# Counting a graph's edges with one-hot matmuls: runs of two edge tiles and two buffer places, in place of four and four

## The chip, the cores and the metric

One Trainium2 chip, of which the kernel uses one core. The metric is the device time of one execution in microseconds (us). TensorE (PE) multiplies, VectorE (DVE) and ScalarE (ACT) work elementwise, GpSimd (POOL) prepares weights here, SyncE (SP) issues transfers. The engines run their own instruction lists and meet at semaphores alone.

## The reference, cut to what matters

Two graph networks over 1250 nodes of 768 features and 20000 edges, sorted by destination, with a self-loop added to each node. The kernel never gathers along edges: it builds a dense matrix of how often node `j` points to node `i`, and turns every later sum over edges into a product with it.

```python
_o = jnp.argsort(dst, stable=True)          # edges arrive sorted by destination
src = src[_o]; dst = dst[_o]                # 20000 each, values 0 to 1249
...
loops = jnp.arange(N, dtype=edge_index.dtype)
src = jnp.concatenate([edge_index[0], loops])
dst = jnp.concatenate([edge_index[1], loops])
x1 = jax.nn.relu(x @ W_ah + b_ah)
xs = [jax.nn.relu(gat_conv(x1, src, dst, W, a_s, a_d, b)) for ...]   # 3 attention layers
node_emb = jnp.concatenate(xs, axis=1)
return jax.nn.relu(node_emb @ W_out + b_out)
# then a layernorm, a second network of two attention layers, a layernorm
```

Inside an attention layer the edges serve for a maximum, a sum of weights and a weighted sum of rows, each grouped by `dst`.

## The kernel before

The program is a sequence of stages, with a barrier of all engines between two of them. The first stage, `counts_and_x1`, makes the count matrix and, woven into it, `x1 = relu(x W_ah + b)`. Everything after it (a projection, the aggregation of layer 0, and so on up to the last layernorm) starts only when the first stage has ended, and uses nothing of its buffers for edges.

Nodes come in 10 tiles of `T` = 125. Edges come in **edge tiles** of 125, and `RUN` edge tiles that follow one another are a **run** (4 edge tiles, 500 edges; `ER` = 40 runs). The edges are loaded with one run per partition, turned by TensorE so that each edge tile is a column (`edge_col`, L236), and the least and the greatest destination of each run are taken (L233, L234). From these DVE works out, for each of the 10 node tiles, the first run that meets it and how many do (L242 to L249, into `range_i`). A run on the border of two node tiles is visited for both.

For a node tile `t`, three engines then run the same hardware loop (`Fori`) over its runs. For each edge tile `h` of the run:

- DVE waits for `hot_free` (that this place is free), and makes `src_hot[:, h, :]`, 125 edges by 1250 nodes, 1 where the node is the edge's source (L264). For the first half of the edge tiles of a run (`BY_DVE` = 2 of 4) it also makes `dst_hot[:, h, :]`, 125 by 125, for the destination (L266). Then it raises `hot_ready`.
- ACT makes `dst_hot` for the other half (`BY_ACT` = 2 of 4): a square of the difference into `apart` (L329), and `relu(1 - square)` after a wait for `hot_free` (L334), and raises `dst_ready`.
- PE waits for both, multiplies `dst_hot` by `src_hot` in three matmuls of 418, 416 and 416 columns (L428), adding up in PSUM (`p_count`), and raises `hot_free` with the third.

The places are numbered by `h`, so `RUN` is also the number of places that go round: the wait for edge tile number `n` (counted over all node tiles) asks that edge tile `n - RUN` has been multiplied.

After the loop of a node tile, ACT copies the row of counts out (L342), PE turns it (L441), and pieces of the product for `x1` are laid between the loops (L457, L471). DVE makes a mask out of the row (L272), rests for the split of `x` (L281, L288) and sums for later weights (L544). POOL splits `W_ah` at the start (L220, L222). All of this is the order of each engine's list, written out by hand in the loops over `b`.

Of the kernel before, what the change touches and what calls it, by code (L numbers as in the profile page):

```python
# [17 lines left out]
T = 125  # L18
NT = N // T
KD = D // 128  # L20
RUN = 4
ER = E // (RUN * T)
SLOPE = 0.2
EPS = 1e-5
# [79 lines left out]
def counts_and_x1(nc, core, src, dst, x, w_ah, b_ah, w_gat, a_gat):  # L104
# [4 lines left out]
    with ExitStack() as ctx:  # L109
        sb, pb, sem = core.tools(ctx)  # L110
        dst_ends = sb("dst_ends", [ER, 2], F32)
        edge_col = sb("edge_col", [T, 2, RUN, 2 * ER], F32)

# [7 lines left out]
        node_no = sb("node_no", [T, N], I16)  # L121
        src_hot = sb("src_hot", [T, RUN, N], BF16)
        dst_hot = sb("dst_hot", [T, RUN, T], BF16)
        BY_DVE = RUN // 2
        BY_ACT = RUN - BY_DVE
        apart = sb("dst_apart", [T, BY_ACT, T], BF16)
# [2240 lines left out]
```

How the kernel before makes its waits and increments, by code:

```python
def wait_apart(eng, sem, value):  # L75
    eng.wait_ge(sem, value)
    eng.sem_inc(waits_done[0], 1)
# [17 lines left out]
    def __call__(self, ins):  # L97
        self.n += 1
        ins.then_inc(self.sem, 1)
        self.eng.wait_ge(self.sem, self.n)
# [83 lines left out]
        @block.sync  # L184
        def _(sp):
            sp.dma_start(edge_i[:, 0, :], src.rearrange("(p e) -> p e", e=RUN * T)).then_inc(edges_in, 16)
            sp.dma_start(edge_i[:, 1, :], dst.rearrange("(p e) -> p e", e=RUN * T)).then_inc(edges_in, 16)
            dma_in_two(sp, x_in[:], rows_of(x)[:, 0:2, :], x_loaded)
            sp.dma_start(bias[:], b_ah).then_inc(bias_in, 16)
            for k in range(KD):
                if k >= 2:
                    sp.wait_ge(w_split, 2 * (k - 1))
                sp.dma_start(w_raw[:, k % 2, :], w_ah[k * 128:(k + 1) * 128, :]).then_inc(w_in[k % 2], 16)
            for b in range(1, NB):
                sp.wait_ge(x_turned, 3 * b)
                dma_in_two(sp, x_in[:], rows_of(x)[:, 2 * b:2 * b + 2, :], x_loaded)
# [1 line left out]
        @block.gpsimd  # L200
# [3 lines left out]
            pool.iota(run_no_i[:], [[1, ER]], base=0, channel_multiplier=0).then_inc(consts, 1)  # L204
            pool.memset(later[:], 1.0).then_inc(later_ready, 1)
            pool.wait_ge(later_ready, 1)
            pool.affine_select(out=later[:], in_=later[:], compare_op=ALU.is_gt, fill=0.0, base=0,
# [19 lines left out]
        @block.vector  # L227
# [1 line left out]
            v = nc.vector  # L229
            step = Chain(dve, steps)
            dve.wait_ge(edges_in, 32)
            step(v.tensor_copy(edge_f, edge_i))
```

## Time and profile before

| | |
|---|---|
| median of 3 runs | 2026.57 us (2025.38 to 2027.65) |
| the profiled execution: its time | 2024.48 us |
| its span, first to last instruction | 2022.8 us |
[...]
| PE busy | 1839.7 us (91%) |
| DVE busy | 1446.6 us (72%) |
| ACT busy | 1022.3 us (51%) |
| POOL busy | 135.5 us (7%) |
| first stage | from 0 to about 244 us of the span |

[...]

### The profile page before, as it was taken

The page shows a single profiled execution, that of the slowest core. Times are in us where ns is not written, and L with a number is a line of the kernel's source. Part 1 is how long each engine was busy: PE and PEld are TensorE (multiplying, and loading weights), DVE is VectorE, ACT ScalarE, POOL GpSimd, SP SyncE. Part 2 cuts the span into 40 slices and gives each one's busy share as a digit, 9 for nine tenths or more (in the row PEclk, how much of TensorE's full clock was granted, in tenths as well). Part 3 has the DMA queues.
Part 4 walks back from the last instruction along what each step waited for, and adds up shares of the span by engine and source line. Part 5 has one row for each costly group of instructions (what it writes and reads, how often), then busy time and mean ns, then how long its engine had stood idle before and what let it go on. Part 6 is the DMA issues. An engine that isn't in the chain of part 4 may idle for free. (4 is left out here: it accounts for less than half of the span.)

```text
span 2022.8 us, 30487 instructions
## 1 busy us (share of the span) xinstructions
PE 1839.7 (91%) x11278; PEld 1768.4 (87%) x11278; DVE 1446.6 (72%) x2470; ACT 1022.3 (51%) x1621; POOL 135.5 (7%) x131
## 2 busy tenths in 40 slices
PE   6998899994999999986999899969999995999898
PEld 5777699994999999985999789969999995999898
DVE  6877669996988988954555339547888885346756
ACT  3555421215798898854121322247788883232533
POOL 5110022200000000000100011100000000000000
PEclk9999899996999999997999899979999997999889
DMA  4221244335274436508544646462442405645302
GB/s 120 62 64 51 66 139 134 104 89 143 75 190 99 117 86 142 140 14 229 183 151 126 161 137 186 139 178 67 130 136 68 131 31 158 173 107 130 104 9 77
DMA packets 182075, 234.76 MB, mean 116 GB/s; under 512 B 76203, under 2 KB 155139, under 8 KB 181692
## 3 DMA queue, kind: packets, MB, share of 16 engines
q1 hardware_dynamic: 173957, 205.36, 36.8%
q0 software_dynamic: 7216, 24.91, 4.2%
q10 hardware_dynamic: 768, 2.70, 0.4%
q8 instruction: 86, 1.41, 0.3%
q14 instruction: 48, 0.39, 0.1%
HBM read 167.89 MB, written 65.03 MB: 115 GB/s over the span
## 5 line engine op out<-in xcount | busy, mean ns | idle before, releaser
L1007 PE MATMUL p_o<-h_in,p 125*125 125x193 f32 x2400 | 398.9, 328 | 25.4 <-DVE p L966 20.9
L1007 PEld LDWEIGHTS p_o<-h_in,p 125*125 125x125 f32 x2400 | 392.9, 188 | 28.5 <-DMA h_in<-h_rows 21.2
L923 ACT ACTIVATE e<-uv,col 125x1250 f32<-125x1250 f32 x240 | 299.2, 1346 | 18.1 <-DMA uv<-uv_rows 14.9
L1566 PE MATMUL p_o<-p_hi,h_parts 125*128 125x416 f32 (+1 forms) x960 | 282.6, 355 | 25.6 <-DVE p_lo L1500 19.4
L1566 PEld LDWEIGHTS p_o<-p_hi,h_parts 125*128 125x128 f32 x960 | 181.7, 189 | 31.8 <-issue 19.6
L961 DVE TENSOR_TENSOR e<-e 125x1250 f32<-125x1250 f32 x120 | 174.3, 1452 | 30.6 <-ACT e L923 30.5
L688 DVE CUSTOM_DVE_ANT_0 max_junk<-src_row,G 125x1250 bf16<-125x1250 f32 x120 | 180.9, 1576 | 8.9 <-DMA src_row<-score_rows 8.2
L775 PE MATMUL p_h<-pw_hi,x1T 128*125 128x384 f32 x720 | 186.1, 339 | 0.0
L966 DVE SCALAR_TENSOR_TENSOR p<-e,CT 125x1250 f32<-125x1250 f32 x120 | 175.3, 1461 | 4.2
L1303 PE MATMUL p_h<-pw_hi,x2T 128*125 128x256 f32 x960 | 174.9, 284 | 0.0
L1566 PE MATMUL p_o<-p_lo,h_parts 125*128 125x416 f32 (+1 forms) x480 | 169.8, 354 | 0.0
L1303 PEld LDWEIGHTS p_h<-pw_hi,x2T 128*125 128x125 f32 x960 | 148.5, 188 | 0.0
L1786 PE MATMUL p_y<-fw_hi,f_hi 128*125 128x384 f32 x360 | 123.7, 344 | 18.5 <-DVE fw_lo L1722 18.5
L1458 ACT ACTIVATE e<-uv,col 125x416 f32<-125x416 f32 (+1 forms) x240 | 139.6, 629 | 0.0
L2014 PE MATMUL p_y<-fw_hi,f_hi 128*125 128x386 f32 x320 | 111.6, 349 | 28.3 <-DVE f_lo L1918 28.3
L1303 PE MATMUL p_h<-pw_lo,x2T 128*125 128x256 f32 x480 | 135.8, 283 | 0.0
L428 PE MATMUL p_count<-src_hot,dst_hot 125*125 125x416 bf16 (+1 forms) x588 | 116.6, 359 | 21.0 <-DVE dst_hot L266 20.0
L775 PEld LDWEIGHTS p_h<-pw_hi,x1T 128*125 128x125 f32 x720 | 130.9, 187 | 0.1
L428 PEld LDWEIGHTS p_count<-src_hot,dst_hot 125*125 125x125 bf16 x588 | 81.3, 144 | 56.6 <-DVE dst_hot L266 27.1
L1786 PE MATMUL p_y<-fw_lo,f_hi 128*125 128x384 f32 x360 | 122.8, 341 | 0.0
L1786 PE MATMUL p_y<-fw_hi,f_lo 128*125 128x384 f32 x360 | 122.5, 340 | 0.0
L775 PE MATMUL p_h<-pw_lo,x1T 128*125 128x384 f32 x360 | 122.1, 339 | 0.0
(245 smaller groups left out, 3491.5 us busy)
## 6 DMA issues: line engine op xcount, KB each, us to landing
f_raw<-turned SPq DMA_DIRECT2D x40, 500.0 KB
h_rows<-h_out SPq DMA_DIRECT2D x32, 560.0 KB
h_parts<-h_rows SPq DMA_DIRECT2D x40, 448.0 KB
uv<-uv_rows SPq DMA_DIRECT2D x24, 546.9 KB
turned<-out_f SPq DMA_DIRECT2D x18, 625.0 KB
G<-turned SPq DMA_DIRECT2D x20, 562.5 KB
h_rows<-h_out SPq DMA_DIRECT2D x24, 424.4 KB
h_in<-h_rows SPq DMA_DIRECT2D x24, 424.4 KB
```

The source lines that it names most:

```text
L428: last = nc.tensor.matmul(p_count[:, i, 0:w], dst_hot[:, h, :], src_hot[:, h, a:a + w], start=False, stop=False, skip_group_check=True)
L688: v.tensor_tensor_reduce(out=junk[:, t % 2, :], in0=src_row[:, h % 2, :], in1=G[:, t, :], scale=1.0, scalar=NO_EDGE, op0=ALU.add, op1=ALU.max,
L775: last = nc.tensor.matmul(p_h[:, (u * NT + t) % 4, 0:width], xp[:, k, at], wp[:, u, k, :], start=(k == 0 and n == 0), stop=(k == KD - 1 an ...
L923: last = a.activation(e[:, g % RING, kind, :], uv[:, hh, kind, :], ACT.Exp, bias=col_src[kind][:, bass.ds(i * 2 + hh, 1), s])
L961: v.tensor_tensor(e[:, g % RING, 0, :], e[:, g % RING, 0, :], e[:, g % RING, 1, :], ALU.max).then_inc(more_ready, 1)
L966: v.scalar_tensor_tensor(p[:, g % RING, :], e[:, g % RING, 0, :], 1.0, CT[:, s, :], ALU.min, ALU.mult).then_inc(p_ready, 1)
L1007: last = nc.tensor.matmul(p_o[:, b, n * 256:n * 256 + C0 + 1], p[:, g % RING, d * T:(d + 1) * T], h_in[:, hh, s, 0:C0 + 1], start=(s == 0 ...
L1303: last = nc.tensor.matmul(p_h[:, n % 4, 0:HALF1], xp[:, k, at], wp[:, q % 2, k, :], start=(k == 0 and j == 0), stop=(k == KD - 1 and j == 2))
L1458: last = a.activation(e[:, g % RING, kind, 0:w], uv[:, i % 2, kind, at:at + w], ACT.Exp, bias=col_src[kind][:, i, s:s + 1])
L1566: last = nc.tensor.matmul(p_o[:, bank(n, c), 0:w], h[:, s, kind, cols].bitcast(F32R), pp[:, g % RING, 0:w], start=(s == 0 and j == 0), sto ...
L1786: last = nc.tensor.matmul(p_y[:, t % 2, half, 0:CW], fp[:, kh, kk, :], wp[:, k, cols], start=(k == 0 and n == 0), stop=(k == KO - 1 and n ...
L2014: last = nc.tensor.matmul(p_y[:, t % 2, 0:CW + 2], fp[:, kh, kk, :], wp[:, k, :], start=(k == 0 and n == 0), stop=(k == K - 1 and n == 2))
```

## The change

One constant. `RUN` goes from 4 to 2, and with it all that is derived from it: `ER` is 80 runs of 250 edges in place of 40 of 500, `BY_DVE` and `BY_ACT` are 1 and 1 in place of 2 and 2, `src_hot` and `dst_hot` have two places in place of four, `apart` one in place of two, and the wait for `hot_free` of edge tile `n` asks for edge tile `n - 2`.

```diff
--- before.py
+++ after.py
@@ -18,7 +18,7 @@
 T = 125
 NT = N // T
 KD = D // 128
-RUN = 4
+RUN = 2
 ER = E // (RUN * T)
 SLOPE = 0.2
 EPS = 1e-5
```

How many runs meet each node tile follows from the sorted `dst` of the inputs. Before: 4, 5, 5, 5, 5, 5, 6, 5, 5, 4, in sum 49 visits or 196 edge tiles. With runs of two: 8, 9, 9, 9, 9, 9, 10, 9, 9, 8, in sum 89 visits or 178 edge tiles.

On DVE, in the body of the loop over runs of a node tile (L259 is the loop itself, L262 the arithmetic of the wait's value, ISA an instruction of the sequencer that sets registers), before and after:

```order
 L264 ISA
 L264 TENSOR_SCALAR src_hot<-node_no,edge_col 125x1250
-L266 ISA
-L266 TENSOR_SCALAR dst_hot<-node_no,edge_col 125x125
-L262 REGISTER_ALU
-L264 ISA
-L264 TENSOR_SCALAR src_hot<-node_no,edge_col 125x1250
-L262 REGISTER_ALU
-L264 ISA
-L264 TENSOR_SCALAR src_hot<-node_no,edge_col 125x1250
 L259 REGISTER_ALU
 L259 COMPARE_AND_BRANCH
```

Each turn of the loop now issues two `src_hot` and one `dst_hot` in place of four and two; their proportion stays.

On PE, the body of the same loop after the change, with its waits (before, it had two edge tiles of the first form and two of the second):

```order
L428 MATMUL p_count<-src_hot,dst_hot 125x418 [waits hot_ready_2]
L428 MATMUL p_count<-src_hot,dst_hot 125x416 x2
L424 REGISTER_ALU
L426 REGISTER_ALU [waits hot_ready_2]
L428 MATMUL p_count<-src_hot,dst_hot 125x418 [waits dst_ready_2]
L428 MATMUL p_count<-src_hot,dst_hot 125x416 x2
L422 REGISTER_ALU
L422 COMPARE_AND_BRANCH
```

The first edge tile of a run waits for DVE alone, the second for DVE's `src_hot` and ACT's `dst_hot`. No instruction moved past another.

Ahead of the loops, on DVE, the edges lie in 80 partitions of 2 x 250 in place of 40 of 2 x 500:

```order
-L232 CAST count_row<-x_f 40x1000
-L233 TENSOR_REDUCE dst_ends<-count_row 40x1
-L234 TENSOR_REDUCE dst_ends<-count_row 40x1
-L236 COPY edge_col<-p_turn 125x8x40
+L232 CAST count_row<-x_f 80x500
+L233 TENSOR_REDUCE dst_ends<-count_row 80x1
+L234 TENSOR_REDUCE dst_ends<-count_row 80x1
+L236 COPY edge_col<-p_turn 125x4x80
```

The same instructions remain, with half the elements in a partition for the first three; PE turns the edges with 4 matmuls at L400 in place of 8.

## Rows read from the trace of the kernel before

**Rows 1.** The page: span, busy engines, PE's busy tenths in 40 slices
```profile
span 2022.8 us, 30487 instructions
PE 1839.7 (91%) x11278; PEld 1768.4 (87%) x11278; DVE 1446.6 (72%) x2470; ACT 1022.3 (51%) x1621; POOL 135.5 (7%) x131
...
PE   6998899994999999986999899969999995999898
```

**Rows 2.** Groups by form, 16 to 240 us: count | busy us, mean ns | idle before
```profile
L428 PE MATMUL p_count<-src_hot,dst_hot 125*125 125x416 bf16 x392 | 107.1, 356 | 0.0
L264 DVE TENSOR_SCALAR src_hot<-node_no,edge_col 125x1250 bf16<-125x1250 int16 x196 | 102.2, 554 | 14.3 <-issue 11.7 <-PE p_count L428 2.5
...
L428 PE MATMUL p_count<-src_hot,dst_hot 125*125 125x418 bf16 x196 | 71.5, 365 | 21.0 <-DVE dst_hot L266 20.0 <-ACT dst_hot L334 0.9
...
L334 ACT ACTIVATE dst_hot<-dst_apart,one_col 125x125 bf16<-125x125 bf16 x98 | 37.8, 397 | 35.6 <-PE p_count L428 31.0
L329 ACT ACTIVATE dst_apart<-node_no,edge_col 125x125 bf16<-125x125 int16 x98 | 33.8, 393 | 10.3 <-issue 7.6 <-ACT dst_hot L334 1.6
```

**Rows 3.** Timeline of DVE, third node tile: start us, length us, instruction
```profile
64.18 0.55 DVE L264 TENSOR_SCALAR src_hot<-node_no,edge_col 125x1250 bf16<-125x1250 int16 x1 [1.42 <-issue]
64.64 0.25 DVE L266 TENSOR_SCALAR dst_hot<-node_no,edge_col 125x125 bf16<-125x125 int16 x1
64.80 0.54 DVE L264 TENSOR_SCALAR src_hot<-node_no,edge_col 125x1250 bf16<-125x1250 int16 x1
65.26 0.25 DVE L266 TENSOR_SCALAR dst_hot<-node_no,edge_col 125x125 bf16<-125x125 int16 x1
...
66.78 0.25 DVE L266 TENSOR_SCALAR dst_hot<-node_no,edge_col 125x125 bf16<-125x125 int16 x1
```

**Rows 4.** Timeline of PE, the third node tile's 60 matmuls
```profile
64.94 11.00 PE L428 MATMUL p_count<-src_hot,dst_hot 125*125 125x418 bf16 x60 [2.03 <-DVE dst_hot L266]
```

**Rows 5.** Timeline, one edge tile that PE waited for (second node tile)
```profile
41.80 0.25 DVE L266 TENSOR_SCALAR dst_hot<-node_no,edge_col 125x125 bf16<-125x125 int16 x1
...
42.10 0.75 PE L428 MATMUL p_count<-src_hot,dst_hot 125*125 125x418 bf16 x3 [0.82 <-DVE dst_hot L266]
```

**Rows 6.** Timeline, windows at 110.0 and 110.6 us: DVE waits for a place
```profile
109.73 0.90 PE L428 MATMUL p_count<-src_hot,dst_hot 125*125 125x416 bf16 x2
...
110.78 0.55 DVE L264 TENSOR_SCALAR src_hot<-node_no,edge_col 125x1250 bf16<-125x1250 int16 x1 [0.32 <-PE p_count L428]
```

**Rows 7.** Timeline, windows at 88.0 and 88.3 us: ACT waits for a place
```profile
87.81 0.51 PE L428 MATMUL p_count<-src_hot,dst_hot 125*125 125x416 bf16 x2
...
88.36 0.40 ACT L334 ACTIVATE dst_hot<-dst_apart,one_col 125x125 bf16<-125x125 bf16 x1
```

**Rows 8.** Timeline ahead of the first loop
```profile
3.52 2.58 DVE L232 CAST count_row<-x_f 40x1000 f32<-40x1000 int32 x1 [3.52 <-DMA x_f<-in_dst]
6.13 0.67 DVE L233 TENSOR_REDUCE dst_ends<-count_row 40x1 f32<-40x500 f32 x1
...
7.65 1.87 PE L400 MATMUL p_turn<-ident,count_row 40*125 40x40 f32 x8 [7.65 <-DVE dst_ends L234]
...
10.60 0.25 DVE L242 TENSOR_SCALAR meets<-p_turn,tile_lo 10x40 f32<-10x40 f32 x1
...
18.99 0.55 DVE L264 TENSOR_SCALAR src_hot<-node_no,edge_col 125x1250 bf16<-125x1250 int16 x1 [1.83 <-issue]
```

**Rows 9.** Timeline, the first node tile: DVE, POOL and PE
```profile
19.61 1.11 DVE L264 TENSOR_SCALAR src_hot<-node_no,edge_col 125x1250 bf16<-125x1250 int16 x1
...
22.98 1.67 POOL L222 TENSOR_TENSOR w_lo<-G,w_hi 128x768 fp32r<-128x768 f32 x1
...
25.11 7.50 PE L428 MATMUL p_count<-src_hot,dst_hot 125*125 125x418 bf16 x39 [0.44 <-ACT dst_hot L334]
```

**Rows 10.** Windows: length, busy us of PE, PEld, DVE, ACT, POOL, granted clock, DMA
```profile
62.00:67.00 5.00, 2.80 (x14) 1.72 (x15) 3.58 (x11) 3.71 (x11) 0.00 (x0) 1.00 0.01 3
105.00:108.00 3.00, 0.97 (x6) 0.33 (x3) 1.58 (x4) 2.82 (x8) 0.00 (x0) 0.96 0.00 0
108.00:111.00 3.00, 2.71 (x8) 1.90 (x9) 2.69 (x9) 1.10 (x4) 0.00 (x0) 0.50 0.00 0
```

## The prediction

> **What bounds the kernel now.** I read the page first [rows 1]. PE is busy for 91% of the span, but this is an average over stages that a barrier parts, so it says nothing of a change in the first of them. The slices show that stage as the first five digits, where PE is not dense. All of it ends in PE work that waits for the counting loops, and the next stage starts behind a barrier, so a microsecond that the loops gain or lose is a microsecond of the kernel.
>
> Then I read the groups of the stage [rows 2]. The counting is 588 matmuls, three for each of 196 edge tiles, and 196 `src_hot` of DVE. PE idled 21.0 us ahead of them, nearly all of it for DVE's `dst_hot`, DVE only 2.5 us for a place that PE had not freed. The two halves of the loop are balanced, and the reader should see from the timeline how exactly. On DVE the first run of a node tile goes `src_hot` at 64.18, `dst_hot` 64.64, `src_hot` 64.80, `dst_hot` 65.26, and the next run's first `dst_hot` is at 66.78, that is 2.14 us after 64.64 [rows 3]. So DVE alone needs 2.14 us a run of four, 0.536 us an edge tile: 0.46 for each `src_hot` and 0.16 more for each second one's `dst_hot`. PE did 60 matmuls in 11.00 us [rows 4], of which the last 0.34 us is the last one's own record (the mean, with the slow ones in it, is 356 ns [rows 2]): 10.7 us over 60 is 0.178 us each, 0.53 us an edge tile. Both run at the same pace, and four places hide the way from one to the other and back.
>
> **What the change does, part by part.**
>
> *Fewer edge tiles.* 49 visits of four are 196 edge tiles, 89 visits of two are 178. If the pace stayed at 0.536 us, 18 fewer would give back 9.6 us.
>
> *Ahead of the loops.* The cast of 1000 elements a partition took 2.58 us, the two reductions over 500 took 0.67 each, and eight transposes with the two behind them start 0.21 us apart [rows 8]. Half the elements in each save 1.3 us of the cast and at most 0.33 each of the reductions (I take 0.55 for both), four transposes fewer save 0.84. Five small operations on `meets`, of 0.25 us for 40 columns or near it, get 80 columns; I charge 0.3 us for all. Net a gain of 2.4 us. Its bounds are 0 (if something that comes later, such as the rows of `x`, is what starts the first loop) and 2.9.
>
> *Two places in place of four.* This is the term that decides. Edge tile `n` can't be written before edge tile `n - 2` has been multiplied. The round of one place is a chain across two engines, and each link has a row:
>
> 1. `src_hot` starts at 0. The `dst_hot` behind it starts 0.46 later and takes 0.25, so it ends at 0.71 [rows 3].
> 2. PE starts on it 0.05 later (41.80 + 0.25 is 42.05, PE's first matmul is at 42.10) [rows 5]. Now 0.76.
> 3. Three matmuls that PE has waited for last 0.75 us from the first start to the last end [rows 5]: three starts 0.18 to 0.23 apart and 0.34 for the last to leave the array. Places are freed by that end. Now 1.51.
> 4. DVE's next `src_hot` starts 0.15 us after the end (109.73 + 0.90 is 110.63, DVE starts at 110.78) [rows 6]; the wait sits on a sequencer's instruction that sets registers, ahead of the operation. Now 1.66; I take 1.67.
>
> In that round both places are used once, so a run of two takes 1.67 us, 0.83 us an edge tile in place of 0.536. The second place must keep up: its `src_hot` starts at 0.62 and ends at 1.16, PE can take it when its first three matmuls are issued (about 0.54 us after 0.76 plus 0.05 for the weight load that it had to wait for, 1.35), it is freed at 1.35 + 0.36 + 0.34 = 2.05, and the next `src_hot` of that place may start at 2.20, while DVE would get to it at 1.67 + 0.62 = 2.29. So the second place is just not the bound. Nor is ACT: it starts 0.04 us after a place is freed (87.81 + 0.51 is 88.32, ACT at 88.36) and needs 0.40 [rows 7], so its `dst_hot` is ready at 2.05 + 0.44 = 2.49, and PE wants it at 1.67 + 1.35 = 3.02. What of the loops' branches and registers stands in DVE's and PE's sequencers lies beside these waits. A bound from below is 1.57 us (each step at its shortest, and no registers set between), one from above 1.80 us (if PE's second edge tile starts late by its own two waits and the branch, and DVE's second place becomes the bound).
>
> Queued behind the waiting instruction on DVE is the rest of its list: the rests of `x`, the mask, the sums for weights. PE waits for the first of these after each loop, as before. Nothing covers a longer loop: the pieces for `x1` come after it in PE's list, not beside it.
>
> *The sum.* A loop over `r` runs takes, from DVE's first start to PE's last end: before 2.144 r + 1.05 (third node tile: 64.18 to 64.94 + 11.00 = 75.94, which is 11.76 for 5 runs [rows 3, 4]), after 1.67 (r - 1) + 2.05. Over ten node tiles: before 49 x 2.144 + 10.5 = 115.6 us; after 79 x 1.67 + 20.5 = 152.4 us. That is 36.9 us more, and it has the 18 edge tiles fewer in it. The gain of 2.4 us ahead of the loops comes off.
>
> Two things run differently from these formulas, and I take them as nearly equal on both sides. While POOL splits `W_ah`, until 22.98 + 1.67 = 24.65 us, DVE's operations take up to twice their time (`src_hot` 1.11 us), so the first loop ended at 25.11 + 7.50 = 32.6 us, 4.0 us later than by the formula [rows 9]; after the change I estimate 4.3. And some of the loops begin at 1.2 GHz: the clock was at 0.50 from 108 us, after PE had been busy for 0.97 of 3.00 us, and eight matmuls started in 2.71 us, 0.34 apart in place of 0.178 [rows 10], which cost 1.3 us. A loop that waits anyway would lose less of it each time, about 0.8, but perhaps more often. Together 0.0 to 0.6; I take none.
>
> So 36.9 - 2.4 = **34.5 us slower**. The profiled execution took 2024.5 us, 2.1 under the median of the runs shown; the same sum on the median gives 2026.6 + 34.5 = 2061.
>
> [...] Whether PE keeps its clock through a loop with a gap in each round is shown by no row. What is shown: the clock stayed at 1.00 from 62 to 67 us with PE busy for 2.80 of 5.00 us, and was at 0.50 from 108 to 111 after 0.97 busy in 3.00 [rows 10]. In the changed loop PE would be busy 1.28 us (0.53 + 0.75) of 1.67, that is 77%, above the first of these, so I let it keep 2.4 GHz. [...]
>
> **The rivals.**
>
> *The pace holds, and fewer edge tiles win.* If the way between the engines were hidden with two places as it is with four, only 178 edge tiles at 0.536 us and the shorter start would be left: 9.6 + 2.4 = 12 us faster, 2015. For it speaks that DVE waited for a place for only 2.5 us in all [rows 2]; against it that this was with four places, that DVE's own 0.71 and PE's 0.75 are in series for one place, and that they alone are 1.46 us, while the point at which the change breaks even is a round of (115.6 + 2.4 - 20.5) / 79 = 1.23 us. I give it 4%.
>
> *The clock goes too.* At 1.2 GHz matmuls of 416 columns start 0.34 us apart [rows 10], and two of them took 0.90 us, so the last record is 0.55 [rows 6]. The first place's round becomes 0.76 + 0.69 for two starts + 0.55 for the last to leave + 0.15 = 2.16 us, 0.5 more a run: 79 x 0.5 is 40 us if all loops ran so, 20 if half did. 2081 to 2101. Against it: in such a loop PE would be busy nearly all the time, and out of a stretch like that (108 to 111) the clock came back in the profile. 9%.
>
> *The change is hidden.* The stage might end by something else, such as POOL's transfers of weights, which wait for DVE; then the time stays at 2026. Nothing in the rows shows such a cover, since ahead of PE's counting no releaser but DVE, ACT and issue stands [rows 2]. 2%.
>
> *The likeliest*, a round of 1.57 to 1.80 us, 85%: 79 x (-0.10 to +0.13) is -8 to +10 us around 2061, and with the unsure start (-0.5 to +2.4) and clock about 2052 to 2074.
>
> **How the numbers follow.** 85% of the chance lies in 2052 to 2074 with soft edges; the range of 2048 to 2077 takes in a shorter chain than I can see and a little of the clock's loss, and leaves out the rest of both rivals. About 0.2%, or 4 us, is what a measurement of this kernel can tell from no change. Faster by more than that only in the first rival, 0.04; the same 0.02; slower 0.94.
>
> **What the profile after would show.** `src_hot` on DVE would now stand behind idle time that ends by PE `p_count`, some 0.5 us a run or 40 us in all; 178 of them, and 534 matmuls. A loop of 9 runs would take 15.4 us from DVE's first start. First loop starting about 2.4 us earlier. ACT's operations keep their length. Stages after the first keep theirs. I would be wrong if DVE's `src_hot` came less than 0.7 us after the former one in the mean, if PE's matmuls in the loops stood at 0.55 us in place of 0.34 (the clock), or if the second place, not the first, was what each round waited for.

## The result, and the profile after

| | before | after |
|---|---|---|
| median of 4 runs each | 2025.97 us (2023.06 to 2027.65) | 2060.28 us (2057.58 to 2063.92) |
| ratio | | 1.0172, 95% interval 1.0151 to 1.0193 |
| the profiled execution: time, span | 2024.48 us, 2022.8 us | 2063.92 us, 2062.2 us |

The change costs 34.3 us. The prediction was 2061 us.

The page of the kernel after, its head and PE's busy tenths in 40 slices, as in [rows 1]:

```profile
span 2062.2 us, 30467 instructions
...
PE 1853.4 (90%) x11220; PEld 1751.2 (85%) x11220; DVE 1446.3 (70%) x2443; ACT 1023.3 (50%) x1603; POOL 136.7 (7%) x131
...
PE   6888889994999999995999899969999995999898
```

PE's share fell by one point only, and DVE did as much work as before in 27 instructions fewer. The page alone shows a kernel that grew by 39 us of span and hardly anything else. The first stage now fills almost five and a half slices of 51.6 us; the first stands at 6 of 10, the others at 8.

Groups by form in the first stage of the kernel after, from 14 to 275 us, as in [rows 2] (count, busy us, mean ns, idle before and what ended it):

```profile
L428 PE MATMUL p_count<-src_hot,dst_hot 125*125 125x416 bf16 x356 | 101.5, 369 | 0.0
L264 DVE TENSOR_SCALAR src_hot<-node_no,edge_col 125x1250 bf16<-125x1250 int16 x178 | 98.5, 554 | 56.5 <-PE p_count L428 43.0 <-issue 12.2
...
L428 PE MATMUL p_count<-src_hot,dst_hot 125*125 125x418 bf16 x178 | 72.0, 404 | 42.1 <-DVE dst_hot L266 37.0 <-ACT dst_hot L334 2.3 <-DVE src_hot L264 1.7
...
L334 ACT ACTIVATE dst_hot<-dst_apart,one_col 125x125 bf16<-125x125 bf16 x89 | 35.5, 399 | 66.2 <-PE p_count L428 65.0
```

An operation costs what it did (554 ns a `src_hot`, 399 against 397 ns an ACT `dst_hot`). What grew is idle time, and on both sides at once: DVE waited 43.0 us for PE to free a place (2.5 before), PE 42.1 us for one-hots (21.0 before). Two engines waiting for each other in turn is what too few places would give; the runs with two and three places in the old loop, below, say whether it is that.

The timeline of DVE within a loop of the kernel after, as in [rows 3] (start us, length us, instruction, idle before it):

```profile
99.45 1.09 DVE L264 TENSOR_SCALAR src_hot<-node_no,edge_col 125x1250 bf16<-125x1250 int16 x2 [0.43 <-PE p_count L428]
100.46 0.25 DVE L266 TENSOR_SCALAR dst_hot<-node_no,edge_col 125x125 bf16<-125x125 int16 x1
101.02 1.20 DVE L264 TENSOR_SCALAR src_hot<-node_no,edge_col 125x1250 bf16<-125x1250 int16 x2 [0.31 <-PE p_count L428]
102.13 0.25 DVE L266 TENSOR_SCALAR dst_hot<-node_no,edge_col 125x125 bf16<-125x125 int16 x1
102.59 0.55 DVE L264 TENSOR_SCALAR src_hot<-node_no,edge_col 125x1250 bf16<-125x1250 int16 x1 [0.21 <-PE p_count L428]
103.35 0.55 DVE L264 TENSOR_SCALAR src_hot<-node_no,edge_col 125x1250 bf16<-125x1250 int16 x1 [0.21 <-PE p_count L428]
103.81 0.25 DVE L266 TENSOR_SCALAR dst_hot<-node_no,edge_col 125x125 bf16<-125x125 int16 x1
...
110.05 0.55 DVE L264 TENSOR_SCALAR src_hot<-node_no,edge_col 125x1250 bf16<-125x1250 int16 x1 [0.51 <-PE p_count L428]
110.51 0.25 DVE L266 TENSOR_SCALAR dst_hot<-node_no,edge_col 125x125 bf16<-125x125 int16 x1
110.67 0.54 DVE L264 TENSOR_SCALAR src_hot<-node_no,edge_col 125x1250 bf16<-125x1250 int16 x1
```

From one `dst_hot` to the next it is 1.67 us (100.46 to 102.13) and 1.68 us (102.13 to 103.81). The prediction had 1.67. Early in the loop both `src_hot` of a turn wait. The wait for the second place shrinks turn by turn (0.43, 0.31 and 0.21 us ahead of the `src_hot` at 99.45, 101.02 and 102.59) and the wait for the first grows by as much (0.21 us at 103.35), until only the first place is waited for (0.51 us at 110.05, none at 110.67). PE's timeline there, as in [rows 4], where 60 matmuls ran without a pause:

```profile
100.13 1.38 PE L428 MATMUL p_count<-src_hot,dst_hot 125*125 125x418 bf16 x6 [0.30 <-DVE src_hot L264]
101.70 3.52 PE L428 MATMUL p_count<-src_hot,dst_hot 125*125 125x418 bf16 x13 [0.19 <-DVE src_hot L264]
```

The second row takes in several turns, since their pauses of about 0.1 us are not shown.

Measured over all loops, from DVE's first `src_hot` of a node tile to the end of PE's last matmul of it, before and after, in us:

```
before 13.63 12.19 11.77 12.21 13.06 13.32 15.46 11.77 13.20  9.85  sum 126.5
after  17.19 15.85 16.23 15.47 16.45 16.56 18.06 16.12 16.41 14.19  sum 162.5
```

That is 36.0 us more in the loops (36.9 by the formula). The last product for `x1` in the stage ended at 276.5 us, where before it ended at 241.2: 35.3 us later. The remaining 4 us of the difference between the two profiled executions lie after the stage, in code that the change leaves alone; it is no more than two executions of one kernel differ by.

The start of the kernel after, as in [rows 8] and [rows 9]:

```profile
3.24 2.07 POOL L210 MEMSET band<- 125x2375 bf16 x1
3.40 2.48 DVE L232 CAST count_row<-x_f 80x500 f32<-80x500 int32 x1 [3.40 <-DMA x_f<-in_dst]
5.91 0.41 DVE L233 TENSOR_REDUCE dst_ends<-count_row 80x1 f32<-80x250 f32 x1
...
6.91 1.10 PE L400 MATMUL p_turn<-ident,count_row 80*125 80x80 f32 x4 [6.91 <-DVE dst_ends L234]
...
9.26 1.54 POOL L222 TENSOR_TENSOR w_lo<-G,w_hi 128x768 fp32r<-128x768 f32 x1
9.78 1.12 DVE L244 SCALAR_TENSOR_TENSOR meets<-run_no_i,meets 10x80 f32<-10x80 int32 x1
10.93 0.74 DVE L245 SCALAR_TENSOR_TENSOR meets<-run_no_i,meets 10x80 f32<-10x80 int32 x1
...
13.08 0.18 DVE L251 CAST range_i<-p_turn 1x30 int32<-1x30 f32 x1 [0.48 <-PE p_turn L410]
...
18.92 0.55 DVE L264 TENSOR_SCALAR src_hot<-node_no,edge_col 125x1250 bf16<-125x1250 int16 x1 [1.84 <-issue]
```

The first loop starts at 18.92 us, not 2.4 us ahead of the former 18.99. The reductions and the transposes did get shorter (0.67 to 0.41, 1.87 to 1.10), but the cast of half as many elements took 2.48 us in place of 2.58, and the two small operations at L244 and L245, over 80 columns in place of 40, took 1.12 and 0.74 us in place of 0.46 and 0.19.

Two stretches of loops of the kernel after, as in [rows 10] (length, then busy us of PE, PEld, DVE, ACT, POOL, then the granted clock, DMA):

```profile
99.80:112.00 12.20, 10.22 (x48) 5.16 (x47) 9.52 (x29) 5.61 (x14) 0.00 (x0) 1.00 0.00 0
...
154.50:165.00 10.50, 8.89 (x41) 4.37 (x40) 8.42 (x25) 4.40 (x11) 0.00 (x0) 1.00 0.00 0
```

PE is busy for 84% of them, with a gap in every turn, and the granted clock stays at 1.00, full speed. In the last turns of a loop PE is busy for 1.28 us of 1.67, the 77% of the prediction, and the clock stays at 1.00 there too. What the clock did do is fall to 0.50 at the head of six loops (four before), for 3.4 us each time. The rival in which it is low through the loops did not come about here.

### The profile page after: what moved, and what is told of

The parts are those of the page before. It is cut to its first block and busy times, and to the rows that moved or that the text cites. A ratio compares the mean times of both kernels' runs of the same rounds, so it can differ in the third digit from the quotient of the medians.

```text
span 2062.2 us, 30467 instructions
## 1 busy us (share of the span) xinstructions
PE 1853.4 (90%) x11220; PEld 1751.2 (85%) x11220; DVE 1446.3 (70%) x2443; ACT 1023.3 (50%) x1603; POOL 136.7 (7%) x131
## 5 line engine op out<-in xcount | busy, mean ns | idle before, releaser
L428 PE MATMUL p_count<-src_hot,dst_hot 125*125 125x418 bf16 x534 | 130.9, 381 | 42.1 <-DVE dst_hot L266 37.0
L428 PEld LDWEIGHTS p_count<-src_hot,dst_hot 125*125 125x125 bf16 x534 | 65.1, 147 | 108.2 <-DVE dst_hot L266 72.3
L264 DVE TENSOR_SCALAR src_hot<-node_no,edge_col 125x1250 bf16<-125x1250 int16 x178 | 98.5, 554 | 56.5 <-PE p_count L428 43.0
```

Source lines behind the costliest of these rows:

```text
L428: last = nc.tensor.matmul(p_count[:, i, 0:w], dst_hot[:, h, :], src_hot[:, h, a:a + w], start=False, stop=False, skip_group_check=True)
```

## The experiments

**The theory** is the chain of the prediction: with two places the round of a place (one-hots, handover, three matmuls, handover back) sets the pace, 1.67 us for each two edge tiles. **The rival** is that the shape of the loop does it: half as many edge tiles in a turn means branches, register arithmetic and waits twice as often for the same work. A third question is where the gain at the start went. All kernels of a group ran on one chip beside runs of the kernel before; each ratio is against those.

### Places alone, the loop as it was

Two kernels keep `RUN = 4`, its 196 edge tiles and its loop, and only wait as if there were two, or three, places (`K` = 2 or 3):

```diff
-dve.wait_ge(hot_free, (before + j) * RUN + (h + 1))
+dve.wait_ge(hot_free, (before + j) * RUN + (h + 1 + RUN - K))
...
-act.wait_ge(hot_free, (before + j) * RUN + (BY_DVE + h + 1))
+act.wait_ge(hot_free, (before + j) * RUN + (BY_DVE + h + 1 + RUN - K))
```

Two places:

> Runs of four edge tiles and four places as before, but DVE and ACT wait for the edge tile two back in place of four back. Only the distance changes; 196 edge tiles remain. Theory (the round of a place sets the pace): with two back, a run of four takes about 3.17 us (two rounds: 0.71 for the one-hots with dst_hot, 0.05, 0.75, 0.15, and one without DVE's dst_hot, 1.5 in all) in place of 2.144, the last edge tile of a loop ends 3.63 us after the last run's start; the ten loops sum to 39 x 3.17 + 36.3 = 160 us against 115.6, so about 44 us slower than before, 2070 us. Rival (the small runs themselves cost: twice as many turns of the loops, branches and registers of the sequencers): no change from before, 2026 us, since the loops have four edge tiles a turn.

Measured: 2067.91 us against 2024.21, ratio 1.0218 (1.0193 to 1.0244), 43.7 us more. DVE's group in the stage, and two of its `src_hot` one run of four apart:

```profile
L264 DVE TENSOR_SCALAR src_hot<-node_no,edge_col 125x1250 bf16<-125x1250 int16 x196 | 109.4, 559 | 51.5 <-PE p_count L428 36.7 <-issue 11.7
```
```profile
100.91 0.55 DVE L264 TENSOR_SCALAR src_hot<-node_no,edge_col 125x1250 bf16<-125x1250 int16 x1 [0.46 <-PE p_count L428]
...
104.16 0.55 DVE L264 TENSOR_SCALAR src_hot<-node_no,edge_col 125x1250 bf16<-125x1250 int16 x1 [0.42 <-PE p_count L428]
```

A run of four takes 3.25 us, 0.81 an edge tile: two rounds of a place, one of 1.66 us with DVE's `dst_hot` in it and one of 1.59 without. The shape of the loop is the old one, and the whole cost is there. Two places are enough to explain the change.

Three places:

> Runs of four and four places, DVE and ACT wait for the edge tile three back. Theory: a round of 1.54 to 1.66 us over three edge tiles is 0.51 to 0.55 us, hardly above the 0.536 us that DVE and PE need anyway, so 0 to 3 us slower than before, 2026 to 2029 us: the cost lies between two and three places, not spread over all. Rival (each place less costs its share): half of what two back costs, some 20 us, 2048 us.

Measured: 2025.54 us, ratio 1.0009 (0.9993 to 1.0025). DVE's group:

```profile
L264 DVE TENSOR_SCALAR src_hot<-node_no,edge_col 125x1250 bf16<-125x1250 int16 x196 | 104.7, 553 | 19.7 <-issue 11.7 <-PE p_count L428 6.2
```

The times can't tell the cost of three places from zero, but their interval reaches up to 5 us, and the profile has a small cost: DVE waits 6.2 us for places in place of 2.5, and the loops of the one profiled execution add up to 132.6 us in place of 126.5, with the clock low at the head of four loops in both. So nearly all of the 44 us, though perhaps not the last 5, lies between two and three places.

### The new loop with four places

If the places are the cost, runs of two with four places should keep the 18 edge tiles saved and lose the rest. The place is chosen by the parity of the turn:

```diff
+PLACES = 4
-src_hot = sb("src_hot", [T, RUN, N], BF16)
+src_hot = sb("src_hot", [T, PLACES, N], BF16)
...
+to = bass.ds((before + j) % 2 * RUN + h, 1)
-hot = v.tensor_scalar(src_hot[:, h, :], node_no[:], edge_col[:, 0, h, at], ...)
+hot = v.tensor_scalar(src_hot[:, to, :], node_no[:], edge_col[:, 0, h, at], ...)
...
-last = nc.tensor.matmul(p_count[:, i, 0:w], dst_hot[:, h, :], src_hot[:, h, a:a + w], ...)
+last = nc.tensor.matmul(p_count[:, i, 0:w], dst_hot[:, to, :], src_hot[:, to, a:a + w], ...)
```

> Runs of two as in the changed kernel, but four places that go round, picked by the parity of the run's number in a register (each matmul and one-hot now has its address from a register). Theory: DVE waits no more, the pace is 0.536 us an edge tile again and 178 of them are left: 178 x 0.536 + 10.5 = 105.9 us of loops against 115.6 before, so 10 us faster than before, 2016 us, less what the addresses in registers cost PE. Rival (small runs cost by their turns of the loops): slower than before, near 2060 us.

Measured: 2067.43 us, ratio 1.0202 (1.0177 to 1.0226). This missed by 51 us: four places, and as slow as two. The weight loads of the loop and DVE's `src_hot` in the stage:

```profile
L432 PEld LDWEIGHTS p_count<-src_hot,dst_hot 125*125 x534 | 77.4, 148 | 102.6 <-issue 90.9
...
L266 DVE TENSOR_SCALAR src_hot<-node_no,edge_col 125x1250 int16 x178 | 99.2, 558 | 47.5 <-PE p_count L432 25.8 <-issue 19.5
```

And the timeline of PE in a loop:

```profile
107.32 1.41 PE L432 MATMUL p_count<-src_hot,dst_hot 125*125 x6 [0.18 <-issue]
109.05 1.45 PE L432 MATMUL p_count<-src_hot,dst_hot 125*125 x6 [0.32 <-issue]
```

A turn takes 1.73 us, but what PE waits for is "issue", 90.9 us of it ahead of the weight loads: for nothing that the profile shows of another engine. I took DVE's 25.8 us of waits for PE as following from PE's pace. My reading, which this run does not show by itself, was that an operand's address in a register costs PE time of its own that a constant address does not. The next kernels test that.

### Addresses in registers, on the loop of before

The first kernel puts the `src_hot` address of two of the three matmuls in a register whose value is always 0, and leaves all else (four edge tiles in a turn, four places) as it was:

```diff
+none = pe.value_load(range_i[0:1, 0, 0:1], min_val=0, max_val=(RUN - 1) * 1)
-last = nc.tensor.matmul(p_count[:, i, 0:w], dst_hot[:, h, :], src_hot[:, h, a:a + w], ...)
+last = nc.tensor.matmul(p_count[:, i, 0:w], dst_hot[:, h, :],
+                        src_hot[:, h, bass.ds(none * ((N - a - w) // 4) + a, w)], ...)
```

> The kernel before (runs of four, four places), with one thing of the four-place kernel of runs of two: two of the three matmuls of each edge tile have the address of src_hot from a register, whose value is always 0. So PE's waits move onto its sequencer and a register is set for each such matmul. First theory, after the run of two with four places came out at 2067 us: registers in the addresses bind PE's sequencer; from that kernel's trace an edge tile costs the sequencer some 0.55 us and the turn of a loop 0.47 more, which for four edge tiles is 2.67 us a turn in place of 2.144, 49 turns, 25 us slower than before, 2050 us. Rival theory: that kernel was slow because a turn of PE's loop with two edge tiles is too short to cover its branch, whatever the addresses; then with four edge tiles a turn there is nothing to pay, 2024 to 2028 us.

Measured: 2026.45 us against 2025.9, ratio 1.0006 (0.9991 to 1.0020). The 25 us of the first theory did not come: with four edge tiles in a turn, the cost of one such operand in two of three matmuls does not show in the time, though the weight loads idled 30.1 us for "issue" in place of 1.6.

### The new loop without places

Two more kernels take PE's data away from the chain. Their PE multiplies slices of a constant tile (`band`), so the counts are left out, and DVE and ACT never wait for a free place; what is left is the loop of two edge tiles with its branches and its waits for `hot_ready` and `dst_ready`:

```diff
-dve.wait_ge(hot_free, (before + j) * RUN + (h + 1))
+dve.wait_ge(hot_ready, (before + j) * RUN + (h + 1))
...
-act.wait_ge(hot_free, (before + j) * RUN + (BY_DVE + h + 1))
...
-last = nc.tensor.matmul(p_count[:, i, 0:w], dst_hot[:, h, :], src_hot[:, h, a:a + w], ...)
+last = nc.tensor.matmul(p_count[:, i, 0:w], band[:, h * T:h * T + T], band[:, h * T + a:h * T + a + w], ...)
```

> The changed kernel, but PE's matmuls of the loops read constants (two pieces of the band of ones and zeros) in place of the one-hots, and so does the small matmul behind each loop. The counts are then not those of the graph. DVE and ACT make the same one-hots, wait for no place (DVE waits for its own work two back), and PE waits for them as before. So a turn still has two edge tiles, with fixed addresses, and nothing goes back from PE. Theory (the way back from PE is the cost of the change, a turn of two edge tiles with fixed addresses is none): DVE's own pace, 1.07 us a turn, 178 x 0.536 + 10.5 = 105.9 us of loops, 10 us faster than before, 2015 us. Rival (turns of two are too short for PE's branch): a turn of 1.2 to 1.7 us, 2028 to 2060 us.

Measured: 2010.48 us against 2024.77, ratio 0.9939 (0.9920 to 0.9958), 14 us faster than before. Nine turns in PE's timeline, and DVE's group:

```profile
108.92 9.86 PE L428 MATMUL p_count<-band 125*125 125x418 bf16 x54 [2.04 <-DVE dst_hot L266]
```
```profile
L264 DVE TENSOR_SCALAR src_hot<-node_no,edge_col 125x1250 bf16<-125x1250 int16 x178 | 92.7, 556 | 12.3 <-issue 12.0 <-DVE src_hot L264 0.2
```

A turn of two edge tiles takes (9.86 - 0.34) / 9 = 1.06 us, the 0.178 us a matmul of before. So the shape of the loop costs nothing, and the rival falls. The 34 us are the cost of two places (44 us in the old loop), less what the 18 edge tiles fewer give back.

The second is the same with the addresses of both operands from registers, as in the kernel with four places:

```diff
-last = nc.tensor.matmul(..., band[:, h * T:h * T + T], band[:, h * T + a:h * T + a + w], ...)
+last = nc.tensor.matmul(..., band[:, bass.ds(((before + j) % 2 * RUN + h) * T, T)],
+                        band[:, bass.ds(((before + j) % 2 * RUN + h) * T + a, w)], ...)
```

> The same with both operands of every matmul of the loops addressed by a register, as in the four-place kernel of runs of two, and again no wait for a place. Theory (in that kernel PE's sequencer was the bound: two edge tiles of three register settings each, the waits on them, and the branch, 1.73 us a turn in its trace): 1.7 us a turn again with nothing to wait for, near 2065 us. Rival (it was still a wait for a place): the pace of DVE, 2015 us. In between would say that both had a part.

Measured: 2041.97 us, ratio 1.0087 (1.0068 to 1.0105), between the two expectations: 31.5 us slower than its twin with constant addresses, and 26 us less over before than the kernel with four places (17.2 against 43.2). Its weight loads in the timeline, one turn apart, and their group:

```profile
103.92 0.40 PEld L428 LDWEIGHTS p_count<-band 125*125 x3 [0.53 <-issue]
...
105.44 0.40 PEld L428 LDWEIGHTS p_count<-band 125*125 x3 [0.53 <-issue]
```
```profile
L428 PEld LDWEIGHTS p_count<-band 125*125 x534 | 78.0, 149 | 82.2 <-issue 67.9
```

With no place to wait for and the one-hots made as fast as in the twin, the addresses on PE alone make a turn last 1.52 us, where constant addresses give 1.06 (0.46 x 79 turns is 36 us, near the 31.5). That explains most of the miss: of the 1.73 us a turn in the kernel with four places, 1.52 come with the addresses on PE. The other 0.21 us are not explained: that kernel also takes the addresses of DVE's and ACT's one-hots from registers, which this one leaves out, and its PE reads the real one-hots; no run parts the two.

### One link of the chain shorter

The kernel after with two matmuls for each edge tile in place of three (it leaves out the sources from 834 on). The chain of the first place loses one start of a matmul:

```diff
-for i, (a, w) in enumerate(CH):
+for i, (a, w) in enumerate(CH[:2]):
```

> The changed kernel with the third of the three matmuls of each edge tile left out, so that edges whose source is node 834 or more are not counted (the rest of the program runs on with such counts). One link of the round shrinks by a matmul's start, 0.178 us. Theory: each of 79 rounds is 0.18 us shorter, 14 us faster than the changed kernel, 2046 us. Rival (DVE's or ACT's own work or branches set the pace of 1.67 us): no change from 2060 us.

Measured: 2049.38 us, ratio 1.0138 (1.0112 to 1.0165); 9 us less than the kernel after (25.2 over before, against 34.3), where 14 were expected. The loops add up to 149.6 us, 12.9 less than after. This is from the fastest of the five executions (2040.09 to 2053.93 us); the slower one was, the lower was its mean granted clock, from 0.953 down to 0.943. Timeline of DVE in a loop:

```profile
121.63 0.55 DVE L264 TENSOR_SCALAR src_hot<-node_no,edge_col 125x1250 bf16<-125x1250 int16 x1 [0.33 <-PE p_count L428]
...
123.13 0.55 DVE L264 TENSOR_SCALAR src_hot<-node_no,edge_col 125x1250 bf16<-125x1250 int16 x1 [0.33 <-PE p_count L428]
```

The round is 1.50 us, exactly one start of 0.17 to 0.18 us less than 1.67. PE's third matmul is thus a link of the chain, though PE is idle for 0.3 to 0.4 us of each turn. In two of its loops, the first and the seventh, the clock was low for 13.6 us on end; windows of the fully clocked sixth loop and of the seventh, and PE's timeline in the seventh:

```profile
152.00:155.00 3.00, 2.27 (x10) 0.76 (x8) 2.55 (x7) 1.60 (x4) 0.00 (x0) 1.00 0.00 0
...
170.00:183.00 13.00, 11.24 (x29) 4.76 (x28) 8.38 (x22) 5.61 (x14) 0.00 (x0) 0.50 0.00 0
```
```profile
172.26 1.65 PE L428 MATMUL p_count<-src_hot,dst_hot 125*125 125x418 bf16 x4 [0.23 <-DVE dst_hot L266]
174.14 1.65 PE L428 MATMUL p_count<-src_hot,dst_hot 125*125 125x418 bf16 x4 [0.23 <-DVE dst_hot L266]
```

At 0.50 a round takes 1.88 us in place of 1.50. So the prediction's second rival is real for a thinner loop. But the clock did not fall from the pauses within a turn: behind the first loop, in this kernel and in the kernel after, every fall came within 2.5 us of a loop's first matmul, and a loop whose clock was at 1.00 behind its head kept it to its end. What changed is how long the clock stayed down. Behind the first loop it was 3.4 us each time in the kernel after, and here 13.6, 6.8 twice and 3.4 us. Three matmuls are no safeguard: the kernel with four places and turns of 1.73 us had a stretch of 6.8 us too.

### ACT out of the chain

The kernel after with both `dst_hot` made by DVE (`BY_DVE = RUN`, ACT's two instructions gone). If ACT or the second place bounded the round, this would change it:

```diff
-BY_DVE = RUN // 2
+BY_DVE = RUN
```

> The changed kernel (runs of two, two places) with dst_hot of both edge tiles made by DVE, none by ACT. DVE's work in a round grows from 1.07 to 1.24 us. Theory: the round of 1.67 us is that of the first place, which is unchanged; the second place comes 0.16 us later, free at 2.28 where DVE wants it at 2.29, so no change from the changed kernel, 2058 to 2064 us. Rival (the changed kernel is slow since PE waits for ACT's dst_hot or DVE's own work): faster by the wait for ACT, or slower by 0.16 us a round, 13 us, 2074 us.

Measured: 2059.33 us against 2025.9, ratio 1.0161 (1.0142 to 1.0180), the same as the kernel after. DVE's timeline:

```profile
99.59 0.55 DVE L263 TENSOR_SCALAR src_hot<-node_no,edge_col 125x1250 bf16<-125x1250 int16 x1 [0.35 <-PE p_count L408]
...
101.27 0.55 DVE L263 TENSOR_SCALAR src_hot<-node_no,edge_col 125x1250 bf16<-125x1250 int16 x1 [0.35 <-PE p_count L408]
```

The round is 1.68 us again. Now one wait of 0.35 stands ahead of the first place alone, since DVE has 0.16 us more to do for the second. The bound is the first place's round; that the second also waits in the kernel after costs nothing. And with ACT out, the second place is not waited for even at the head of this loop: in the kernel after, PE's second edge tile in the same node tile's loop waited 0.41 us for ACT's first `dst_hot`, and there the second place fell behind.

### POOL out of the way at the start

The kernel after with POOL's clearing of `band` and what follows it held back until DVE has found the ranges:

```diff
+pool.wait_ge(ranges_found, 1)
 for m in (band, ident_b, zeros_b):
```

> The changed kernel with POOL waiting for the ranges before it fills its constants and splits the weights, so that DVE works alone ahead of the loops. It tells why the start didn't become shorter. Theory (POOL and DVE hold each other up while both work): the cast of 80 x 500 comes from 2.48 down to 1.3 us or less, the operation at L244 from 1.12 to 0.3, ranges are ready 2 us or more before 13.1 us. In time the first loop then has POOL's split beside it for longer, so 2058 to 2062 us in all. Rival (the cast takes its 2.5 us whatever its size, and POOL has no part in it): cast 2.4 to 2.6 us again.

Measured: 2056.98 us, ratio 1.0154 (1.0131 to 1.0178). The start of it on DVE:

```profile
3.22 0.42 DVE L233 CAST count_row<-x_f 80x500 f32<-80x500 int32 x1 [3.22 <-DMA x_f<-in_dst]
...
7.54 0.23 DVE L245 SCALAR_TENSOR_TENSOR meets<-run_no_i,meets 10x80 f32<-10x80 int32 x1
...
9.45 0.18 DVE L252 CAST range_i<-p_turn 1x30 int32<-1x30 f32 x1 [0.48 <-PE p_turn L411]
...
17.24 1.88 DVE L265 TENSOR_SCALAR src_hot<-node_no,edge_col 125x1250 bf16<-125x1250 int16 x1 [1.82 <-issue]
```

The cast takes 0.42 us in place of 2.48, the small operation 0.23 in place of 1.12, and the ranges are known at 9.45 us in place of 13.08. These operations were slow in the kernel after because POOL worked at the same time: there the cast ended at 5.88 us, just behind POOL's clearing of `band` at 5.31, and L244 at 10.90, just behind POOL's `w_lo` at 10.80. But the first loop starts only 1.7 us earlier, among others because ACT's first operation now waits 1.99 us for `one_col`, which POOL sets late. The loop then takes 21.3 us in place of 17.2. POOL's split of `W_ah` lies beside more of it, to 30.9 us in place of 25.3 (its first `src_hot` took 1.88 us), and PE's matmuls in it were slow for longer, with records of 0.55 us until 33.7 us of the span in place of 28.1, at a granted clock that the traces of both give as 1.00; the two shares were not measured apart. It ends at 38.5, after 36.1 in the kernel after. The stage's last product for `x1` ends at 277.1 us (276.5 in the kernel after), and the intervals of the two ratios overlap, so nothing was gained that could be told.

### A version that beats both

The saving of 18 edge tiles is real, and so is the need for places. This kernel takes ranges by edge tile in place of by run, so that any edge tile may be the first of a node tile, and goes through them six to a turn, each with a place and an address of its own; a node tile's number of turns is rounded up, and each of the ten takes three here (30 turns, 180 edge tiles). For the sixth `src_hot` and some small tiles it borrows room that the stage does not yet use.

```diff
+ET = E // T
+BODY = 6
...
-for h in range(RUN):
-    dve.wait_ge(hot_free, (before + j) * RUN + (h + 1))
-    at = bass.ds(first + j, 1)
-    hot = v.tensor_scalar(src_hot[:, h, :], node_no[:], edge_col[:, 0, h, at], ...)
+for h in range(BODY):
+    dve.wait_ge(hot_free, (before + j) * BODY + (h + 1))
+    at = bass.ds(first + j * BODY + h, 1)
+    hot = v.tensor_scalar(src_at[h], node_no[:], edge_col[:, at], ...)
```

> A kernel made of what was learned: a turn of the loops has six edge tiles and six places with fixed addresses, and starts at the edge tile, not at the run, at which a node tile begins. Least and greatest destination are taken for each edge tile (160 in place of 40 runs), turns are rounded up to whole ones, surplus edge tiles meet no node and add 0. 30 turns, 180 edge tiles, where before were 49 turns, 196 edge tiles. Some small buffers lie in others that are unused then, to make room. Theory: the pace stays at 0.536 us and 16 edge tiles fewer give 8.6 us; the ranges cost DVE four small operations and double columns, 1 to 2 us; so 6 to 8 us faster than before, 2017 to 2019 us where before is 2025. Rival (fewer edge tiles don't count, since something else sets the length of the stage): same as before or slower by the 1 to 2 us.

Measured: 2014.89 us (2012.34 to 2018.87) against 2025.9, ratio 0.9951 (0.9936 to 0.9965): 11 us faster than before, where 6 to 8 were expected, and 45 faster than after. DVE's `src_hot` in the stage, and PE's 54 matmuls of a node tile:

```profile
L268 DVE TENSOR_SCALAR src_hot<-node_no,edge_col 125x1250 bf16<-125x1250 int16 x150 | 79.5, 547 | 13.3 <-issue 13.2
```
```profile
66.86 3.05 PE L432 MATMUL p_count<-src_hot,dst_hot 125*125 125x418 bf16 x15 [2.15 <-DVE dst_hot L270]
...
73.50 2.85 PE L432 MATMUL p_count<-src_hot,dst_hot 125*125 125x418 bf16 x15
76.19 0.69 PE L432 MATMUL p_count<-G,dst_hot 125*125 125x418 bf16 x3
```

DVE waits for PE no more. The loops add up to 114.3 us in place of 126.5. The first starts 1.2 us later (20.19 against 18.99: the ranges take more small operations, over 160 columns), and the stage's last product for `x1` ends at 229.4 us, 11.8 earlier than before. Of the 12.2 us gained in the loops, 8.6 are the 16 edge tiles fewer at 0.536 us. The rest fits the clock: behind the first loop it was low at the head of one loop in place of four, and in the kernel before such a head made a loop of five runs about 1.2 us longer (13.06 to 13.32 against 11.77 to 12.21 us). This part is from one profiled execution of each and may differ in others.

## Why the prediction was right, point by point

- **The round of a place** was right in its mechanism and its size: 1.67 forecast, 1.67 and 1.68 in the profile, 1.68 with ACT out of it, and shorter by one matmul start, 1.50, when a matmul was left out. Two places in the old loop gave 0.81 us an edge tile and +44 us, without any other part of the change.
- **The sum over the loops**: 36.9 us forecast, 36.0 measured. The fewer edge tiles are in it: the same two places with 196 edge tiles cost 43.7 us, with 178 they cost 34.3. The difference of 9.4 fits what the timelines give, 196 x 0.81 - 178 x 0.835 = 10 us.
- **The start** was off: a gain of 2.4 us forecast, 0.1 measured. The mis-sized term is the cast, which was taken to halve with its elements. It took 2.48 us after beside POOL's clearing of `band` (3.24 to 5.31) and 0.42 with POOL held back; the 2.58 us before also lay beside that clearing (3.21 to 5.28), but no run took POOL away there. The 0.3 us for the small operations was too little for the same reason: L244 and L245 alone took 1.12 + 0.74 in place of 0.46 + 0.19, which is 1.2 us more; with POOL held back they took 0.23 each. The reductions and transposes came as forecast.
- **The second place** was called "just not the bound", to be wanted at 2.29 us and free at 2.20. It is waited for in the first turns of a loop only. Its own round is the shorter, 1.57 us from one `src_hot` to the next (101.02 to 102.59), so it gains 0.1 us on the first place in each turn, until it is no longer waited for; from then on DVE starts it 0.62 us after the first (110.05 and 110.67), as the prediction had it. What was left out is the head of the loop: the second place fell behind where ACT's first `dst_hot` came late (four of the ten loops, 0.29 to 0.81 us) or the clock was low. The kernel without ACT, whose second place did not fall behind in the loop shown, has the same pace. One of the signs that I had named as against me, a wait for the second place, did show; it fades within a loop, and the first place's round stays at 1.67 us with and without it.
- **The first loop** took 17.2 us, that is 3.5 over the formula's 13.7, where 4.3 were forecast. The prediction put the excess down to POOL's split alone; PE's matmul records of 0.55 us until 25.9 us of the span before, and 28.1 after, say that PE was slow there too: it is their length where the granted clock is 0.50 (median 0.554 us from 108 to 111 us before). In the first loop the traces of both give 1.00 all the same, so what made them slow there is not shown. And one `src_hot` of the kernel before took 1.82 us, so "up to twice" was short. **The clock** was low at the head of six later loops in place of four, as "perhaps more often" had it, and stayed at 1.00 inside them; such a head made a loop of nine runs some 0.7 us longer, where 0.8 were forecast. The two together, taken as equal on both sides, were a microsecond less in the kernel after; that is the 0.9 us by which the loops' sum was off.
- **Terms that no run shows.** The time that a last matmul needs "to leave the array" is shown by no run; what the traces give is the length of its record, a median of 0.341 us at a granted clock of 1.00 (kernel after, 100 to 112 us) and of 0.554 at 0.50 (72 to 76 us). Nor do they give a frequency: what the prediction names in GHz is in them a share of full speed, 1.00 or 0.50.
- **The rivals.** That the pace holds fell with DVE's 43.0 us of waits; that the clock goes too did not happen here, but did in part with two matmuls, and a round at 0.50 was priced at 2.16 us and took 2.23 in the kernel after (73.20 to 75.43); that the change is hidden fell with the stage's end, 35.3 us later.
- The loops' 36.0 and the start's gain of 0.1 make 35.9, the end of the stage says 35.3, and the medians 34.3. The 2061 us owes some of its nearness to two errors of about a microsecond or two that cancel: 2.3 us too much gained at the start, 0.9 too much charged in the loops.

## What to carry to other kernels

When two engines hand buffers to each other, write down the round of one buffer from rows (make, hand over, use, hand back) and divide by the number of buffers; if that is more than the slower engine's own pace, expect it to be the pace, however idle both engines look. Here it was 1.67 us over two, 0.83 us an edge tile against 0.536, and nearly all of the step was between two and three places, so halving a constant that was at once the grain of the work and the number of its buffers undid a good grain by too few buffers; make the two separate constants. And let the loop's body name its buffers by constants, unrolled, since choosing among four by a register at run time cost as much here as having two (ratios 1.0202 and 1.0172).

## What the runs showed of the hardware that I had not expected

- An address in a register was not free on PE. With both operands of six matmuls a turn addressed so, and no data to wait for, PE's weight loads idled 67.9 us for "issue" and a turn took 1.52 us in place of 1.06. With four edge tiles in a turn and one such operand in two of three matmuls it cost no time that could be told (ratio 1.0006, 0.9991 to 1.0020).
- Operations of DVE took longer beside POOL's, small ones too, though not all: the reductions at the start took 0.41 us each beside it and without it. A cast of 80 x 500 from int32 took 2.48 us beside POOL's clearing of a tile and 0.42 us without, and an operation on 10 x 80 took 1.12 us beside POOL's split of the weights and 0.23 without; a `src_hot` of 0.55 us took 1.88 us when it began beside that split. POOL lost nothing at the clearing (2.07 us beside the cast, 2.08 without it). Each time the DVE operation ended 0.1 to 0.6 us behind POOL's (5.88 after 5.31, 10.90 after 10.80, 19.12 after 18.77), as if it had been held until then. Moving POOL's work only moved the cost.
- The granted clock stayed at 1.00 through the turns of loops in which PE paused in every turn of 1.67 us and was busy for 77 to 84%. Among the loops behind the first it fell, to 0.50, at their heads alone, at six of the nine in the kernel after. After such a fall it came back in 3.4 us there, and in up to 13.6 us in loops with a third fewer matmuls.
- The two places, going round between the same two engines, had rounds of different length, 1.67 and 1.57 us. The longer set the pace, and the wait for the other faded from turn to turn (0.43, 0.31, 0.21 us, then none).
